# Mamba mixer with an expert stage on one core: a product delayed past the next operation, new orders on all engines, first columns through delta

## The chip, the cores and the metric

The kernel runs on 1 core of a Trainium2 chip. The metric is the time of one execution on the device in microseconds (us), as a median of several runs. All arithmetic is float32 but for a few one-hot gathers in the expert stage.

## The reference

The input x is (32, 256, 128). A mixer and an expert layer follow each other, each with a layer norm before and after and an addition to x. Only the mixer is touched by this change. Cut to what matters:

```python
combined = x @ in_proj_w                       # 128 -> 2 * 256
u, x_gate = split(combined, 2)
u = silu(depthwise_conv3(u) + conv_b)          # over time, SAME
delta, b, c = split(u @ x_proj_w, [256, 272])  # 256, 16 and 16 columns
delta = softplus(delta @ dt_proj_w + dt_proj_b)
a = -exp(A_log)                                # 256 x 16
for t in range(256):                           # h starts at 0
    h = exp(delta_t * a) * h + delta_t * b_t * u_t
    y_t = sum over the 16 states of h * c_t
y = (y + u * D_param) * silu(x_gate)
out = y @ out_proj_w
```

## The kernel before

**Tiling.** The 32 sequences are worked on in 16 pairs (`PAIRS`). A tile has 128 partitions and N = 512 columns: two sequences of 256 steps side by side. The 256 channels are two halves h of 128; for the recurrence they are laid out as 64 channels times two groups of eight states, so that a pair has 16 items (`ITEMS`), each with two states: a tile 128 x 1024 that holds four sequences in a row.

**One item.** ScalarE (ACT) makes the decay factors exp(a * delta) by two activations (`decays`, L497) from `dup`, the copy of delta that DMAs spread over the partitions. GpSimd (POOL) makes the inputs delta*u*b (`times_b`, L677); for the four items 2, 3, 8 and 9 TensorE (PE) does, by transposes of `prod` (`fill`, L383). VectorE (DVE) scans (`scan`, L739). The states are multiplied by c on DVE (`times_c`, L748) or on POOL (L686; the table `ON_POOL` says which items). PE adds the products up in the bank `yp` (`sums(step)`, L351, one for two items), and DVE multiplies by the gate (`gate`, L763). Since the scan runs across sequence borders, the factor at each sequence's first step must be 0: ACT writes zeros there (`first_columns`, L482 and L493).

**Buffers.** Factors or inputs lie in three PSUM buffers (`da`, table `BUFFER`) and in a ring of 8 SBUF tiles (`states`). The middle PSUM buffer is lent once a pair to the softplus of the next pair.

**The next pair's inputs** are made beside the current pair's scans, in one PSUM bank `mp`: `DELTA0`, `DELTA1`, `BC`, `OUT` (of the pair before), `BT`, `Z0`, `Z1`, `CONV0`, `T0`, `T1`, `CONV1`. Each is a `project` on PE and an `evacuate` on ACT. The softplus goes around the engines: exp and +1 on ACT, `lost` on DVE (L753), `log` on ACT (L545), four matmuls on PE (`softplus`, L359 and L361), a copy on ACT (L549), then delta*u on DVE (`inputs`, L757). SyncE then spreads delta, delta*u and the rows of b and c by DMA (`spread`).

**Order.** Nothing is scheduled by a program: each engine has a function `body(n, ...)` that lists its operations of pair n by hand, called for pair 0, in a loop over pairs 1 to 12, and for pairs 13 to 15. All engines are joined by counting semaphores, so a listed operation waits for its operands and whatever stands behind it waits with it. On DVE most products stand right behind their own scan:

```python
                scans(7)
                c(7)
                scans(8)
                c(8)
                scans(9)
                c(9)
                if not last:
                    inputs(n + 1, 1 - par)
```

Ahead of pair 0, `turn(q)` on PE and `turned(q)` on ACT transpose the normed x of four pairs each, for q = 0 to 3; `write_whole` (L368) then writes the middle PSUM buffer once.

## Time and profile before

| | |
|---|---|
| median of 3 runs | 1345.49 us (1344.47 to 1346.88) |
| time of the profiled execution | 1343.1 us |
| its span | 1341.3 us |
| mean granted TensorE clock | 0.95 of full |
| first scan of the mixer starts | 76.00 us |
| last gate of the mixer starts | 862.41 us |

The span goes from the first to the last instruction of the profiled execution. A start is counted from the span's start. The mixer's recurrence fills the stretch between the last two rows of the table; the expert layer, with the same code in both kernels, comes after it. An engine that is busy all the time is not proof of a bound by itself: one has to see which engine never waits.

### The profile page before, as it was taken

The page shows a single profiled execution, that of the slowest core. Times are in us where ns is not written, and L with a number is a line of the kernel's source. Part 1 is how long each engine was busy: PE and PEld are TensorE (multiplying, and loading weights), DVE is VectorE, ACT ScalarE, POOL GpSimd, SP SyncE. Part 2 cuts the span into 40 slices and gives each one's busy share as a digit, 9 for nine tenths or more (in the row PEclk, how much of TensorE's full clock was granted, in tenths as well). Part 3 has the DMA queues.
Part 4 walks back from the last instruction along what each step waited for, and adds up shares of the span by engine and source line. Part 5 has one row for each costly group of instructions (what it writes and reads, how often), then busy time and mean ns, then how long its engine had stood idle before and what let it go on. Part 6 is the DMA issues. An engine that isn't in the chain of part 4 may idle for free. (4 is left out here: it accounts for less than half of the span.)

```text
span 1341.3 us, 17233 instructions
## 1 busy us (share of the span) xinstructions
PE 1124.2 (84%) x4904; PEld 574.4 (43%) x4904; DVE 1071.5 (80%) x1399; ACT 970.3 (72%) x1876; POOL 894.5 (67%) x492
## 2 busy tenths in 40 slices
PE   3678898888898898888889886556998899999896
PEld 2333333333342342333333332144755336666695
DVE  6469999999999999999999999785483952222288
ACT  3677798788889879879879876355433966666786
POOL 0168999999999999999999999622011776000066
PEclk9989999999999999999999988867998999999998
DMA  5627446455535635734745654200000001111013
GB/s 166 146 48 156 88 117 146 109 114 125 139 84 125 152 71 125 171 69 116 166 90 116 143 113 125 75 0 1 1 1 24 0 1 35 35 47 35 12 33 95
DMA packets 48493, 114.52 MB, mean 85 GB/s; under 512 B 5824, under 2 KB 20928, under 8 KB 42304
## 3 DMA queue, kind: packets, MB, share of 16 engines
q1 hardware_dynamic: 46864, 112.62, 35.5%
q10 hardware_dynamic: 1584, 1.36, 0.3%
q8 instruction: 21, 0.34, 0.1%
q14 instruction: 24, 0.20, 0.0%
HBM read 75.16 MB, written 5.24 MB: 60 GB/s over the span
## 5 line engine op out<-in xcount | busy, mean ns | idle before, releaser
L677 POOL TENSOR_TENSOR states<-b_dup,dup 128x1024 f32<-128x1024 f32 x192 | 450.7, 2367 | 61.6 <-DMA dup<-dd 57.1
L686 POOL TENSOR_TENSOR states<-states,X 128x1024 f32<-128x1024 f32 x128 | 301.6, 2361 | 49.7 <-DVE states L739 49.7
L351 PE MATMUL yp<-states,fold 128*64 128x512 f32 x1024 | 258.5, 629 | 17.0 <-DVE states L748 16.5
L739 DVE TENSOR_TENSOR_SCAN states<-da,states 128x1024 f32<-128x1024 f32 x112 | 250.7, 2272 | 19.2 <-ACT da L497 19.2
L497 ACT ACTIVATE da<-dup,decay 128x510 f32<-128x510 f32 x384 | 246.5, 686 | 5.1 <-DVE states L739 5.1
L739 DVE TENSOR_TENSOR_SCAN da<-da,states 128x1024 f32<-128x1024 f32 x80 | 182.5, 2281 | 0.6 <-POOL states L677 0.6
L748 DVE TENSOR_TENSOR states<-da,X 128x1024 f32<-128x1024 f32 x128 | 156.7, 1225 | 6.7
L351 PEld LDWEIGHTS yp<-states,fold 128*64 128x64 f32 x1024 | 65.2, 142 | 181.1 <-issue 139.5
L1663 DVE TENSOR_TENSOR hx<-glx,upx 128x512 f32<-128x512 f32 x64 | 41.3, 684 | 126.6 <-ACT glx L1628 118.2
L1852 POOL TENSOR_SCALAR put<-row_t,slot_i,slot_w 128x256 f32<-128x256 f32 x25 | 31.1, 1246 | 146.5 <-PE yss L1734 146.5
L297 PE MATMUL mp<-xhT,w_conv 128*128 (+1 forms) x192 | 93.1, 621 | 25.3 <-ACT prod L526 23.7
L739 DVE TENSOR_TENSOR_SCAN da<-states,da 128x1024 f32<-128x1024 f32 x48 | 109.4, 2280 | 3.5 <-PE da L383 1.8
L526 ACT ACTIVATE prod<-mp,b_col 128x256 f32<-128x256 f32 x256 | 96.7, 492 | 5.8 <-PE mp L323 5.6
L1636 ACT ACTIVATE XG<-dpx 32x512 f32 (+1 forms) x96 | 56.5, 588 | 40.4 <-PE dpx L1601 39.6
L497 ACT ACTIVATE states<-dup,decay 128x510 f32<-128x510 f32 x128 | 84.4, 708 | 0.0
L383 PE MATMUL da<-ident,prod 128*128 128x128 f32 x512 | 70.6, 282 | 9.9 <-DVE states L748 6.4
L383 PEld LDWEIGHTS da<-ident,prod 128*128 128x128 f32 x512 | 57.6, 144 | 45.7 <-issue 18.9
L297 PEld LDWEIGHTS mp<-xhT,w_conv 128*128 128x128 f32 x192 | 34.5, 193 | 83.1 <-issue 43.2
L309 PE MATMUL mp<-uz,w_delta 128*128 128x512 f32 x128 | 63.2, 617 | 7.1 <-ACT uz L629 3.5
L1601 PEld LDWEIGHTS dpx<-wd,hx 128*128 128x128 f32 x512 | 62.0, 192 | 14.8 <-issue 14.8
L1591 PE MATMUL gpx<-XG,wg 128*128 (+1 forms) x128 | 65.5, 593 | 1.1 <-PEq L1399 1.1
L1592 PE MATMUL upx<-XG,wu 128*128 (+1 forms) x128 | 65.3, 592 | 0.0
(200 smaller groups left out, 2045.8 us busy)
## 6 DMA issues: line engine op xcount, KB each, us to landing
dup<-dd SPq DMA_DIRECT2D x128, 256.0 KB, 7.7
X<-bc_rows SPq DMA_DIRECT2D x64, 512.0 KB, 8.2
b_dup<-bc_rows SPq DMA_DIRECT2D x32, 768.0 KB, 8.1
out<-X SPq DMA_DIRECT2D x3, 1024.0 KB, 5.1
wg<-in_wgT SPq DMA_DIRECT2D x16, 128.0 KB, 2.1
wu<-in_wuT SPq DMA_DIRECT2D x16, 128.0 KB, 2.2
wd<-in_wdT SPq DMA_DIRECT2D x16, 128.0 KB, 2.3
bc_rows<-bcf SPq DMA_DIRECT2D x16, 64.0 KB, 1.6
```

The source lines that it names most:

```text
L297: last = nc.tensor.matmul(mp[:].rearrange("p (b t) -> p b t", b=2), w_conv[:, tap, h * P:(h + 1) * P], xhT[:, bass.ds(2 * m, 2), tap:tap + ...
L309: last = nc.tensor.matmul(mp[:], w_delta[:, c, h * P:(h + 1) * P], u[:, c, :], start=(c == 0), stop=(c == 1))
L351: last = nc.tensor.matmul(yp[64 * i:64 * i + 64, :], fold[:], states[:, (2 * step + i) % RING, s, :], start=False, stop=(q == 3 and s == S ...
L383: last = nc.tensor.transpose(da[:, BUFFER[i], s, c * P:(c + 1) * P], prod[:, c, s, 2 * h + g].rearrange("p k d -> p (k d)"), ident[:])
L497: ins = nc.scalar.activation(factors[:, s, :].rearrange("p (b t) -> p b t", b=2)[:, :, 1:S], src[:, :, 1:S], ACT.Exp, scale=decay[:, col:c ...
L526: last = nc.scalar.activation(prod[:, c, s, :, sh, :], mp[:, 2 * P * k:2 * P * (k + 1)].rearrange("p (g d) -> p g d", d=64), ACT.Copy, sca ...
L677: nc.gpsimd.tensor_tensor(states[:, i % RING], b_dup[:, par, s0:s0 + SPI, :], dup[:, par, 1, h, g, :].unsqueeze(1).broadcast_to([P, SPI, N ...
L686: nc.gpsimd.tensor_tensor(states[:, i % RING], states[:, i % RING], c_dup[:, par, s0:s0 + SPI, :], ALU.mult).then_inc(hc_pool, 1)
L739: nc.vector.tensor_tensor_scan(to.rearrange("p s t -> p (s t)"), factors.rearrange("p s t -> p (s t)"), inputs.rearrange("p s t -> p (s t) ...
L748: nc.vector.tensor_tensor(states[:, i % RING], da[:, BUFFER[i]], c_dup[:, par, s0:s0 + SPI, :], ALU.mult).then_inc(hc_dve, 1)
L1591: nc.tensor.matmul(gp[:, h], wg[:, par, h * P:(h + 1) * P], x, start=True, stop=True).then_inc(gp_ready, 1)
L1592: nc.tensor.matmul(up[:, h], wu[:, par, h * P:(h + 1) * P], x, start=True, stop=True).then_inc(up_ready, 1)
```

## The change

- The table `ON_POOL` changes from (0, 2, 4, 5, 6, 10, 11, 14) to (0, 2, 4, 5, 6, 8, 12, 15): both engines keep eight products a pair, and the product of the last item, 15, now is POOL's.
- All products on DVE but that of item 7 (in the first pair that of item 3 too) get another operation between scan and product. `inputs` moves behind scan 10, `gate(n, par, 0)` right behind `inputs`.
- Zeros are no longer written to the first columns. Instead the first step of each sequence in delta gets the value 2.9e12 (`far`), so that the exponential of it times a negative number is 0. For this `decay` is clamped from below ahead of its exponential, and the exponentials of a factor cover 512 columns without a gap. The write to delta is one more small activation a pair, which waits for the copy ahead of it.
- The second convolution goes from PSUM through Silu; the large Silu covers three of four tiles (128x1536 for 128x2048).
- Ahead of pair 0, the stages T0 and T1 move between the transposes. `CONV0` of pair 1 is evacuated behind items 0 and 1. ACT waits for `write_whole` by `bank_set`.
- PE, ACT and POOL get new lists in `body`.

**DVE, first pair, items 7 to 12, before.** L739 is a scan (listed as SCALAR_TENSOR_TENSOR), L748 a product with c, L757 `inputs`, L763 `gate`:

```order
L739 SCALAR_TENSOR_TENSOR da<-da,states 128x1024
L748 TENSOR_TENSOR states<-da,X 128x1024
L739 SCALAR_TENSOR_TENSOR da<-states,da 128x1024
L748 TENSOR_TENSOR states<-da,X 128x1024
L739 SCALAR_TENSOR_TENSOR da<-states,da 128x1024
L748 TENSOR_TENSOR states<-da,X 128x1024
L757 TENSOR_TENSOR dd<-da,uz 128x1024
L739 SCALAR_TENSOR_TENSOR states<-da,states 128x1024 x2
L763 TENSOR_TENSOR uz<-yp,uz 128x512
L739 SCALAR_TENSOR_TENSOR da<-da,states 128x1024
L748 TENSOR_TENSOR states<-da,X 128x1024
```

The same place in the changed kernel, items 7 to 12 (each line number is two higher):

```order
L741 SCALAR_TENSOR_TENSOR da<-da,states 128x1024
L750 TENSOR_TENSOR states<-da,X 128x1024
L741 SCALAR_TENSOR_TENSOR states<-states,da 128x1024
L741 SCALAR_TENSOR_TENSOR da<-states,da 128x1024
L741 SCALAR_TENSOR_TENSOR da<-da,states 128x1024
L759 TENSOR_TENSOR dd<-da,uz 128x1024
L765 TENSOR_TENSOR uz<-yp,uz 128x512
L750 TENSOR_TENSOR states<-da,X 128x1024 x2
L741 SCALAR_TENSOR_TENSOR da<-da,states 128x1024
L741 SCALAR_TENSOR_TENSOR states<-da,states 128x1024
```

Scans 8, 9 and 10 now follow each other, `inputs` and the gate come after them, and the products of items 9 and 10 stand behind the gate.

**ACT, from the first delta copy to the first factors, before.** L567 is `turned`, L526 the evacuation of T0 and T1, L508 that of Z0 or Z1, L506 that of CONV0, L497 the factors:

```order
L549 ACTIVATE dd<-da 128x1024
L517 ACTIVATE b_col<-mp 128x16
L567 ACTIVATE xhT<-da 128x2x256 x4
L508 ACTIVATE uz<-mp 128x512
L567 ACTIVATE xhT<-da 128x2x256 x4
L508 ACTIVATE uz<-mp 128x512
L567 ACTIVATE xhT<-da 128x2x256 x4
L526 ACTIVATE prod<-mp,b_col 128x4x64 x16
L506 ACTIVATE uz<-mp,conv_b 128x512
L493 ACTIVATE da<-zeros 128x4
L497 ACTIVATE da<-dup,decay 128x2x255 x2
```

Now:

```order
L547 ACTIVATE dd<-da 128x1024
L549 ACTIVATE dd<-far 128x4
L515 ACTIVATE b_col<-mp 128x16
L524 ACTIVATE prod<-mp,b_col 128x4x64 x8
L567 ACTIVATE xhT<-da 128x2x256 x4
L506 ACTIVATE uz<-mp 128x512
L524 ACTIVATE prod<-mp,b_col 128x4x64 x8
L567 ACTIVATE xhT<-da 128x2x256 x4
L506 ACTIVATE uz<-mp 128x512
L567 ACTIVATE xhT<-da 128x2x256 x4
L495 ACTIVATE da<-dup,decay 128x512 x4
```

The two blocks of eight (T0, T1) now stand ahead of the last transposed tiles, and the factors of items 0 and 1 follow those tiles directly.

**PE, first pair, around the softplus, before.** L383 is `fill`, L316 BT, L359 and L361 the softplus, L302 Z0 or Z1, L351 `sums`:

```order
L383 MATMUL da<-ident,prod 128x128 x8
L316 MATMUL mp<-ident,bcf 128x32 x4
L359 MATMUL da<-dd,neg_ident 128x512
L361 MATMUL da<-dd,ident 128x512
L359 MATMUL da<-dd,neg_ident 128x512
L361 MATMUL da<-dd,ident 128x512
L383 MATMUL da<-ident,prod 128x128 x8
L302 MATMUL mp<-xhT,w_z 128x512
L351 MATMUL yp<-states,fold 64x512 x4
```

Now:

```order
L385 MATMUL da<-ident,prod 128x128 x8
L361 MATMUL da<-dd,neg_ident 128x512
L363 MATMUL da<-dd,ident 128x512
L361 MATMUL da<-dd,neg_ident 128x512
L363 MATMUL da<-dd,ident 128x512
L385 MATMUL da<-ident,prod 128x128 x8
L318 MATMUL mp<-ident,bcf 128x32 x4
L353 MATMUL yp<-states,fold 64x512 x4
L304 MATMUL mp<-xhT,w_z 128x512
L353 MATMUL yp<-states,fold 64x512 x4
```

BT moved behind the second `fill`, and `sums(2)` ahead of Z0.

```diff
-        ON_POOL = (0, 2, 4, 5, 6, 10, 11, 14)
+        ON_POOL = (0, 2, 4, 5, 6, 8, 12, 15)
...
@@ PE, ahead of the pairs
             project(BT, 0, 0, before(BT))
+            project(T0, 0, 0, before(T0))
             turn(1)
             project(Z0, 0, 0, before(Z0))
+            project(T1, 0, 0, before(T1))
             turn(2)
             project(Z1, 0, 0, before(Z1))
             turn(3)
             pe.wait_ge(tp_free, PAIRS)
-            write_whole(da[:, SOFT])
-            project(T0, 0, 0, before(T0))
-            project(T1, 0, 0, before(T1))
+            write_whole(da[:, SOFT]).then_inc(bank_set, 1)
@@ PE, body
                 fill(n, first, 2)
+                fill(n, first, 3)
+                ahead(DELTA0)
                 if not first:
                     sums(n - 1, 1 - par, 7)
-                fill(n, first, 3)
-                ahead(DELTA0)
+                ahead(DELTA1)
                 sums(n, par, 0)
-                ahead(DELTA1)
+                ahead(BC)
                 sums(n, par, 1)
-                ahead(BC)
                 if not first:
                     output(n - 1, 1 - par, place(n, OUT))
                 fill(n, first, 8)
-                ahead(BT)
                 if not last:
                     softplus(n + 1)
                 fill(n, first, 9)
+                ahead(BT)
+                sums(n, par, 2)
                 ahead(Z0)
-                sums(n, par, 2)
+                sums(n, par, 3)
                 ahead(Z1)
-                sums(n, par, 3)
                 conv_ahead(CONV0)
@@ ACT, decays
-                    if (first and j < 0) or i == AFTER_SOFT or on_pe(j % ITEMS) or not on_pool(j % ITEMS):
-                        nc.scalar.activation(first_columns(factors), zeros[:], ACT.Copy)
...
-                    ins = nc.scalar.activation(factors[:, s, :].rearrange("p (b t) -> p b t", b=2)[:, :, 1:S], src[:, :, 1:S],
-                                               ACT.Exp, scale=decay[:, col:col + 1])
+                    ins = nc.scalar.activation(factors[:, s, :], dup[:, par, 0, h, g, :], ACT.Exp, scale=decay[:, col:col + 1])
@@ ACT, evacuate
-                    last = nc.scalar.activation(uz[:, 1 - par, 2 + h, :], mp[:], ACT.Identity, bias=conv_b[:, h:h + 1])
+                    kind = ACT.Silu if h and not is_at(m, 0) else ACT.Identity
+                    last = nc.scalar.activation(uz[:, 1 - par, 2 + h, :], mp[:], kind, bias=conv_b[:, h:h + 1])
@@ ACT, softplus
-                nc.scalar.activation(delta, soft(m), ACT.Copy).then_inc(delta_ready, 1)
+                nc.scalar.activation(delta, soft(m), ACT.Copy).then_inc(delta_copied, 1)
+                act.wait_ge(delta_copied, m + 1)
+                nc.scalar.activation(first_columns(delta), far[:], ACT.Copy).then_inc(delta_ready, 1)
@@ ACT, body, from the factors of item 7 on
                 factors(7)
+                if not last:
+                    log(n + 1)
+                factors(8)
                 if not first:
                     evacuate(OUT, n - 1, 1 - par, place(n, OUT))
-                if not last:
-                    log(n + 1)
-                factors(8, 9)
-                ahead(BT)
+                factors(9)
                 if not last:
                     softplus(n + 1)
+                factors(10)
+                ahead(BT)
                 ahead(Z0)
-                factors(10)
                 ahead(Z1)
-                factors(11, 12, 13)
+                factors(11, 12)
                 if not is_at(n, PAIRS - 2, PAIRS - 1):
                     evacuate(CONV0, n + 2, par, place(n, CONV0))
+                factors(13)
+                ahead(T0)
                 factors(14)
-                ahead(T0)
+                ahead(T1)
                 factors(15)
-                ahead(T1)
@@ DVE, body, now
+                scans(0, 1, 2)
                 c(1)
+                scans(3)
                 if not first:
                     gate(n - 1, 1 - par, 1)
                 c(3)
                 scans(4, 5, 6)
                 if not last:
                     lost(n + 1)
                 scans(7)
                 c(7)
+                scans(8, 9, 10)
                 if not last:
                     inputs(n + 1, 1 - par)
                 gate(n, par, 0)
+                c(9, 10)
+                scans(11, 12)
+                c(11)
+                scans(13, 14)
+                c(13, 14)
+                scans(15)
...
@@ POOL, body, now
+                b(0, 1)
                 if not first:
+                    times_c(n - 1, 1 - par, 0, 15)
                 c(0)
+                b(4, 5, 6)
                 c(2)
+                b(7)
+                c(4, 5)
+                b(10)
+                c(6)
+                b(11)
+                c(8)
+                b(12, 13, 14)
+                c(12)
                 b(15)
```

## Rows read from the trace of the kernel before

**Rows 1.** Windows: us, busy PE, PEld, DVE, ACT, POOL, clock, DMA; pairs 0, 7

```profile
76.00:129.40 53.40, 44.13 (x148) 18.36 (x146) 48.09 (x28) 43.59 (x84) 44.97 (x20) 0.90 0.45 100
421.80:470.60 48.80, 43.21 (x170) 17.70 (x168) 48.38 (x30) 40.92 (x78) 46.63 (x21) 0.97 0.52 119
```

**Rows 2.** DVE's timeline: start, duration, instruction, [idle before, releaser]

```profile
467.12 2.27 DVE L739 TENSOR_TENSOR_SCAN da<-da,states 128x1024 f32<-128x1024 f32 x1
469.42 1.23 DVE L748 TENSOR_TENSOR states<-da,X 128x1024 f32<-128x1024 f32 x1
470.56 2.28 DVE L739 TENSOR_TENSOR_SCAN states<-da,states 128x1024 f32<-128x1024 f32 x1
472.76 2.27 DVE L739 TENSOR_TENSOR_SCAN da<-da,states 128x1024 f32<-128x1024 f32 x1
475.14 1.23 DVE L748 TENSOR_TENSOR states<-da,X 128x1024 f32<-128x1024 f32 x1
476.28 0.68 DVE L763 TENSOR_TENSOR uz<-yp,uz 128x512 f32<-128x512 f32 x1
```

**Rows 3.** POOL's groups in pair 7: busy, mean ns of one, idle before them

```profile
L686 POOL TENSOR_TENSOR states<-states,X 128x1024 f32<-128x1024 f32 x8 | 18.8, 2360 | 2.2 <-DVE states L739 2.2
```

**Rows 4.** Groups of the whole span: the first-column writes

```profile
L493 ACT ACTIVATE da<-zeros 128x4 f32<-128x4 f32 x129 | 23.3, 180 | 34.7 <-DVE dd L757 21.8 <-DVE states L748 11.4 <-DVE states L739 1.4
```

**Rows 5.** Timelines of DVE, ACT and PE around the softplus of one pair

```profile
489.08 1.20 DVE L753 SCALAR_TENSOR_TENSOR dd<-da,dd 128x1024 f32<-128x1024 f32 x1
...
490.31 1.01 ACT L545 ACTIVATE da<-da 128x1024 f32<-128x1024 f32 x1 [0.26 <-DVE dd L753]
...
495.11 1.03 ACT L549 ACTIVATE dd<-da 128x1024 f32<-128x1024 f32 x1 [1.08 <-PE da L361]
...
490.23 1.07 PE L316 MATMUL mp<-ident,bcf 32*128 32x32 f32 x8
491.37 1.12 PE L359 MATMUL da<-dd,neg_ident 128*128 128x512 f32 x2
...
494.90 1.04 PE L383 MATMUL da<-ident,prod 128*128 128x128 f32 x8
495.78 1.02 PE L302 MATMUL mp<-xhT,w_z 128*128 x2
496.73 1.94 PE L351 MATMUL yp<-states,fold 128*64 128x512 f32 x8
```

**Rows 6.** Timeline of PE: the wait that comes before a slow stretch

```profile
457.74 0.66 PE L323 MATMUL mp<-ident,dd 128*128 128x128 f32 x4 [2.12 <-ACT uz L506]
...
459.24 3.53 PE L351 MATMUL yp<-states,fold 128*64 128x512 f32 x8
```

**Rows 7.** Timelines of ACT, PE and DVE ahead of the first scan

```profile
58.96 0.60 ACT L567 ACTIVATE xhT<-da 128x512 f32<-128x512 f32 x1 [0.42 <-PE da L394]
62.07 3.03 ACT L526 ACTIVATE prod<-mp,b_col 128x256 f32<-128x256 f32 x8 [2.51 <-PE mp L323]
...
74.00 0.69 ACT L506 ACTIVATE uz<-mp,conv_b 128x512 f32<-128x512 f32 x1 [5.12 <-PE mp L297]
...
59.61 1.98 PE L368 MATMUL da<-uz,ident 128*128 128x512 f32 x4 [0.69 <-ACT xhT L567]
...
68.93 5.03 PE L297 MATMUL mp<-xhT,w_conv 128*128 128x512 f32 x6 [3.12 <-ACT prod L526]
...
48.78 1.23 DVE L757 TENSOR_TENSOR dd<-da,uz 128x1024 f32<-128x1024 f32 x1 [5.95 <-ACT dd L549]
...
76.00 2.29 DVE L739 TENSOR_TENSOR_SCAN states<-da,states 128x1024 f32<-128x1024 f32 x1 [17.78 <-ACT da L497]
```

**Rows 8.** DVE's timeline in the last pair: a wait, the last scan, the last gate

```profile
830.92 2.30 DVE L739 TENSOR_TENSOR_SCAN da<-da,states 128x1024 f32<-128x1024 f32 x1 [0.57 <-POOL states L677]
...
855.47 2.27 DVE L739 TENSOR_TENSOR_SCAN da<-da,states 128x1024 f32<-128x1024 f32 x1
862.41 0.69 DVE L763 TENSOR_TENSOR uz<-yp,uz 128x512 f32<-128x512 f32 x1 [3.41 <-PE yp L351]
```

More of the change, by code:

```diff
@@ L180, in mamba @@
         block = ctx.enter_context(nc.Block())
+        LEAST, FAR = -24.0, 2.9e12
         STAGES = DELTA0, DELTA1, BC, OUT, BT, Z0, Z1, CONV0, T0, T1, CONV1 = range(11)
-        BEFORE = (CONV0, CONV1, DELTA0, DELTA1, BC, BT, Z0, Z1, T0, T1)
+        BEFORE = (CONV0, CONV1, DELTA0, DELTA1, BC, BT, T0, Z0, T1, Z1)
         before = BEFORE.index
@@ L491, in decays @@
                         free(act, n - 1, j + ITEMS)
-                    if (first and j < 0) or i == AFTER_SOFT or on_pe(j % ITEMS) or not on_pool(j % ITEMS):
-                        nc.scalar.activation(first_columns(factors), zeros[:], ACT.Copy)
-                src = dup[:, par, 0, h, g, :].rearrange("p (b t) -> p b t", b=2)
                 for s in range(SPI):
                     col = (2 * h + g) * NSP + s0 + s
-                    ins = nc.scalar.activation(factors[:, s, :].rearrange("p (b t) -> p b t", b=2)[:, :, 1:S], src[:, :, 1:S],
-                                               ACT.Exp, scale=decay[:, col:col + 1])
+                    ins = nc.scalar.activation(factors[:, s, :], dup[:, par, 0, h, g, :], ACT.Exp, scale=decay[:, col:col + 1])
                 ins.then_inc(da_ready, 1)
@@ L573, in _ @@
             act.wait_ge(eps_ready, 1)
+            act.wait_ge(far_set, 1)
             inverse(0, 0, QT)
@@ L594, in _ @@
             evacuate(BT, 0, 0, before(BT))
+            evacuate(T0, 0, 0, before(T0))
             turned(1)
             evacuate(Z0, 0, 0, before(Z0))
+            evacuate(T1, 0, 0, before(T1))
             turned(2)
@@ L599, in _ @@
             turned(3)
-            evacuate(T0, 0, 0, before(T0))
-            evacuate(T1, 0, 0, before(T1))
-            evacuate(CONV0, 1, 1, len(BEFORE))
             act.wait_ge(tp_free, PAIRS)
             act.wait_ge(decay_ready, 2)
-            act.wait_ge(zeros_set, 1)
+            act.wait_ge(bank_set, 2)
             def body(n, par, uses, first, last):
@@ L619, in body @@
                 factors(0, 1)
+                if first:
+                    evacuate(CONV0, 1, 1, len(BEFORE))
+                factors(2)
                 if last:
-                    factors(2)
                     act.wait_ge(mp_free, place(n - 1, T1) + 1)
@@ L625, in body @@
                     no = len(BEFORE) + 1 if first else place(n - 1, CONV1)
+                    act.wait_ge(mp_free, no)
+                    nc.scalar.activation(uz[:, par, 0:3, :], uz[:, par, 0:3, :], ACT.Silu).then_inc(silu_done, 1)
                     evacuate(CONV1, n + 1, 1 - par, no)
-                    factors(2)
-                    act.wait_ge(mp_free, no + 1)
-                    nc.scalar.activation(uz[:, par, :, :], uz[:, par, :, :], ACT.Silu).then_inc(silu_done, 1)
                 nc.scalar.preload_act_table_set(LOG_EXP)
@@ L634, in body @@
                 ahead(DELTA0)
-                factors(4, 5)
+                factors(4)
                 ahead(DELTA1)
@@ L818, in scans, with c @@
                         scan(n, i)
-                def c(i):
-                    times_c(n, par, uses, i)
-                if not first:
-                    times_c(n - 1, 1 - par, 0, ITEMS - 1)
-                scans(0, 1)
+                def c(*items):
+                    for i in items:
+                        times_c(n, par, uses, i)
+                scans(0, 1, 2)
                 c(1)
+                scans(3)
                 if not first:
                     gate(n - 1, 1 - par, 1)
-                scans(2, 3)
                 c(3)
```

38 lines of the change are left out of this document (8 added, 30 removed).

## The prediction

> **What bounds it now.** I read the page first: DVE, ACT, PE and POOL all show nines in the middle of the span, so a share decides nothing. Next the windows by pair [rows 1]: pair 7 lasts 48.8 us, in which DVE is busy 48.38, POOL 46.63, PE 43.21 and ACT 40.92; pair 0 lasts 53.4 with the same DVE work. Then the timelines of that stretch. On DVE no instruction has an idle time before it, so **DVE paces the pairs**: its order and the distance from one start to the next are the time. POOL waits 2.2 us a pair, always for a scan [rows 3], so it follows DVE and has some 2 us of slack. Scan 0 of pair 7 starts at 421.8, that of pair 8 at 470.56 [rows 1, 2], 48.75 apart, and so through all pairs but the first.
>
> In DVE's timeline the reader is to see a small thing [rows 2]. A scan starts 2.20 us after the scan before it (470.56 to 472.76), less than its own 2.27 of duration, since the two overlap. A product behind its own scan starts 2.30 (467.12 to 469.42) or 2.38 (472.76 to 475.14) after it: it waits for the scan's end. A product is followed after 1.14. A pair has eight products behind their own scans; over 2.20 they cost 0.10 to 0.19 each, 1.06 together.
>
> **The change, part by part.**
>
> *Gaps on DVE.* Seven of eight products get something between them and their scan; item 7 keeps its gap (0.19). 1.06 - 0.19 = 0.87 us a pair goes, and no DVE instruction is added or dropped: 48.75 - 0.87 = 47.88. The Trainium skill speaks against this (VectorE: DVE Perf Modes, Rules for kernel authors): chained operations drain the pipe regardless, so one should reduce the number of operations, not semaphores. By that rule this term is 0 (a rival below). Rows 2 disagree with the rule, with 2.20 against 2.38; by the rows the term stands.
>
> *New waits on DVE.* I laid the new lists out with the start distances of the trace, from scan 0 at 0: `lost` at 18.3 us, scan 9 6.85 after it, scan 10 9.05, `inputs` 11.25, gate 12.4, scan 11 15.3. What they wait for starts at `lost` too. From rows 5: `lost` at 489.08, log at 490.31 (+1.23), PE's softplus at 491.37 (+2.29), second `fill` at 494.90 (+5.82), done by 495.78 (+6.70), ACT's copy at 495.11 (+6.03). *Scan 9* needs that `fill`: about 6.85, a tie. Before, product 8 and a gap lay in between and gave it 8.1. *Scan 10* needs its factors, now behind the copy, its wait and the new small write: 6.03 + 1.03 + 0.15 + 1.3 = 8.5, 0.5 to spare. *The gate* needs `sums(3)`: 6.70 + BT 1.0 + sums 1.9 + Z0 0.95 + sums 1.94 + 0.05 = 12.55 [rows 5], some 0.2 late. *Scan 11*'s factors stand on ACT behind Z1, which PE starts at 12.45: 12.45 + 1.1 + 0.5 + 1.3 = 15.4, late by 0.1, but the gate's delay already covers that. These waits don't add up; the largest counts: **0.2 a pair**. Bounds: 0 if each tie is won; at the upper end 1.6 more in a pair in which PE's clock falls inside the chain, for eight `sums` matmuls took 3.53 us in place of 1.94 at the lower level of the clock [rows 5, 6]. I take 0.2, since that fall came behind a wait of PE of 2.12 us for the evacuation of CONV0, and in the new order I find none above 1.6. So 48.75 - 0.87 + 0.2 = 48.08, and **14 pairs (1 to 14) give 14 x 0.67 = 9.4 us**.
>
> *POOL.* 20 operations of 2.33, 46.6 a pair. Product 15 now waits for the last scan of the pair before, product 12 for scan 12; laid out likewise these two waits are 0.8 and 0.7, 46.6 + 1.5 = 48.1, as DVE. POOL's inputs come 3 us or more ahead of their scans. Cost 0; bounds 0 and 0.7 a pair (POOL again idle 2.2, which makes 48.8).
>
> *ACT.* Twelve first-column writes a pair of 0.18 [rows 4], half hidden, go; the large Silu loses a quarter of its columns; one small write and one wait come. ACT is busy 40.92 of 48.8, so this is worth 0 by itself. Exponentials over 512 for 510 columns: nothing. Tightest are the factors of items 14 and 5 (0.2 and 0.3 to spare); a miss would be of that size.
>
> *DMA.* SyncE's list is the same. `inputs` comes 18.6 us ahead of the next scan 0, as before; the b rows and delta land as they did. 0.
>
> *Start.* Before, ACT ends the last transposed block at 58.96 + 0.60 = 59.56, then come `write_whole` (1.98), T0 and T1 with 3.03 us on ACT each and a wait of PE, CONV0 (5.03 at the lower clock) and its evacuation; scan 0 starts at 76.00 [rows 7]: 16.4 us. Now only `write_whole` and the first factors stand there, 1.98 + 1.2 = 3.2. T0 and T1 push the blocks back: T0 must wait for `inputs` (48.78 + 1.23), 1.6 us later than ACT went on before, two evacuations 5.7, T1's round over PE 0.7, less 2.6 for seven waits like that of 0.42 [rows 7] which they fill: 5.4. Scan 0 at 59.56 + 5.4 + 3.2 = 68.2, **7.8 earlier**. Bounds: 4 (a stretch of lower clock on the way, and no wait filled) and 9.
>
> *Pair 0.* It lasts 53.4, 4.65 over a later pair [rows 1], for waits for factors and `fill`. Laid out anew, scan 2 waits 1.2 for its `fill` behind CONV1 and scan 5 0.95 for factors behind DELTA1: 2.1 remain, 2.6 go, with 0.67 as above **3.3**. PE had the lower clock for parts of this pair (0.90 mean), and what starts a pipeline has such waits: I **give back 1.7**, one stretch on the path. Bounds 0 and 5.
>
> *Last pair.* Eight products in place of seven stand ahead of the last scan, +1.14; six gaps, -0.77; the wait of 0.57 for POOL [rows 8], gone. The last product is now POOL's, 2.36 for 1.23 [rows 3, 2]: +1.13. From last scan to last gate 6.94 [rows 8] grows to 8.1. Together **+0.9**.
>
> *Behind the mixer* the code is the same; its clock may fall otherwise, 1 us either way.
>
> Sum against the profiled execution's 1343.1: -9.4 - 7.8 - 3.3 + 1.7 + 0.9 = -17.9, 1325.2. The median of the runs stands 2.4 above the profiled time: **1327.6**.
>
> **Rivals.**
> 1. *Nothing from the gaps.* DVE may need the time between two operations in any case, so that a product costs the same wherever it stands. Then only start, pair 0 and end are left, -7.8 - 2.6 + 1.7 + 0.9 = -7.8, 1337.7. Against it: 2.20 next to 2.38 [rows 2]. 0.07. This is what the Trainium skill's rule named above (VectorE: DVE Perf Modes, Rules for kernel authors) would make of the change.
> 2. *POOL paces.* It keeps 2.2 us of waits [rows 3] beside its 46.6 of work, and a pair stays at 48.8: also 1337.7. Against it: its new waits come to 1.5. 0.07.
> 3. *The start gains nothing*: T0, held by `inputs`, pushes the blocks back by as much as is saved behind them: 1327.6 + 7.8 = 1335.4. Against it: 16.4 us stand there to be replaced by 3.2. 0.05.
> 4. *PE's chain from log to gate paces in half the pairs*, since the lower clock falls into it: 7 x 1.6 = 11.2, 1338.8. For it: such a stretch is in some seven pairs today, hidden behind work that never was close; now three things hang on PE within 0.2. 0.09.
> 5. *Slower.* The same chain, the lower clock in it in every pair and two waits of the new lists beside it (the first-column write ahead of item 10's factors, Z1 ahead of item 11's): 1.6 + 0.4 = 2.0 a pair more, 28: 1355.6. From 17.9 / 14 = 1.3 us more a pair on it is slower than before. For it: gate, scan 9 and scan 11 used to have 1 to 5 us of slack. Against it: no PE wait as long as today's 2.12. 0.04.
> 6. *Every tie won, no lower clock at the start*: 1327.6 - 2.8 - 1.7 = 1323.1. 0.08.
>
> **Numbers.** The forecast has 0.60, within 1323 to 1332. About 0.2% (2.7 us) is what a measurement of this kernel can tell from no change. Faster 0.94 (all but rival 5 and a tail), same 0.02, slower 0.04. The range takes in the bounds of the start and rivals 1, 2, 3 and 6: 1321 to 1338; rivals 4 and 5 lie outside.
>
> **What would show it.** Right: first scan near 68; gates 48.1 apart; DVE idle 0.1 to 0.3 a pair, released by PE ahead of scan 9 or the gate; products after another operation start 2.20 behind a scan; POOL idle 1.5 a pair for scans 12 and 15; last gate some 18 us earlier. Wrong: gates still 48.7 apart with no idle time on DVE (rival 1), DVE idle above 1 us a pair for PE (rivals 4, 5), POOL's inputs as releasers, or a first scan after 72.

## The result, and the profile after

| | before | changed |
|---|---|---|
| median of the runs | 1345.55 us (1339.35 to 1348.56) | 1337.4 us (1331.6 to 1348.22) |
| time of the profiled execution | 1343.1 us | 1338.06 us |
| `inputs` of pair 0 starts | 48.78 us | 47.50 us |
| first scan | 76.00 us | 72.50 us |
| last gate | 862.41 us | 855.35 us |

The ratio is 0.995, with a 95% interval of 0.9935 to 0.9964: by the medians 8 us faster, where the forecast was 18. The time lies inside the range, but less than half of the gain came. The first scan at 72.50 is also one of the prediction's own signs of being wrong ("a first scan after 72"). Single executions of one kernel lie 9 to 17 us apart at most, so a profile alone shows where time goes, and the medians how much.

Windows of the changed kernel, with the columns of rows 1: pair 0, and one later period of 48.6 us, which starts 10.7 us ahead of scan 0 of pair 7:

```profile
72.50:124.80 52.30, 43.09 (x150) 17.18 (x150) 47.64 (x27) 41.05 (x70) 44.13 (x19) 0.97 0.46 101
405.70:454.30 48.60, 42.32 (x169) 17.44 (x168) 48.03 (x29) 39.62 (x68) 46.46 (x20) 1.00 0.54 120
```

A pair takes 48.6 us for 48.75. DVE's busy time fell by 0.35, and the pair by no more than 0.2. So DVE must wait somewhere. Its timeline in one pair, scans 4 to 6 and then from `lost` on (L755 is `lost`, L741 a scan, L750 a product, L759 `inputs`, L765 the gate):

```profile
428.01 2.28 DVE L741 TENSOR_TENSOR_SCAN states<-da,states 128x1024 f32<-128x1024 f32 x1
430.47 4.47 DVE L741 TENSOR_TENSOR_SCAN states<-da,states 128x1024 f32<-128x1024 f32 x2 [0.18 <-ACT da L495]
434.86 1.20 DVE L755 SCALAR_TENSOR_TENSOR dd<-da,dd 128x1024 f32<-128x1024 f32 x1
...
439.51 2.28 DVE L741 TENSOR_TENSOR_SCAN states<-states,da 128x1024 f32<-128x1024 f32 x1
441.76 2.30 DVE L741 TENSOR_TENSOR_SCAN da<-states,da 128x1024 f32<-128x1024 f32 x1
443.96 2.27 DVE L741 TENSOR_TENSOR_SCAN da<-da,states 128x1024 f32<-128x1024 f32 x1
446.15 1.21 DVE L759 TENSOR_TENSOR dd<-da,uz 128x1024 f32<-128x1024 f32 x1
447.57 0.69 DVE L765 TENSOR_TENSOR uz<-yp,uz 128x512 f32<-128x512 f32 x1 [0.21 <-PE yp L353]
448.17 2.35 DVE L750 TENSOR_TENSOR states<-da,X 128x1024 f32<-128x1024 f32 x2
450.52 2.30 DVE L741 TENSOR_TENSOR_SCAN da<-da,states 128x1024 f32<-128x1024 f32 x1
452.73 2.27 DVE L741 TENSOR_TENSOR_SCAN states<-da,states 128x1024 f32<-128x1024 f32 x1
454.91 1.20 DVE L750 TENSOR_TENSOR states<-da,X 128x1024 f32<-128x1024 f32 x1
456.02 4.66 DVE L741 TENSOR_TENSOR_SCAN da<-da,states 128x1024 f32<-128x1024 f32 x2
460.59 2.33 DVE L750 TENSOR_TENSOR states<-da,X 128x1024 f32<-128x1024 f32 x2
```

Product 11 starts 2.18 us behind its neighbour (452.73 to 454.91) and is followed after 1.11: the gap is gone, as forecast. But small waits have come, and the rows print only two of them as idle, at less than their size. The others show in the distances. Scan 9 comes 2.25 behind scan 8 for 2.20; the gate 1.42 behind `inputs` for 1.12; scan 11 2.35 behind the two products, which run E5 below shows as 2.26; scans 13 and 14 as a couple take 4.66 for 4.47. Earlier in the pair scan 5 comes 2.46 behind scan 4 for 2.19 (428.01 to 430.47), held by its factors. Together 0.05 + 0.30 + 0.09 + 0.19 + 0.27 = **0.90 us a pair**, where I had put 0.2.

PE's and ACT's timelines of the same stretch answer to rows 5 (L543 log, L361 softplus, L385 `fill`, L353 `sums`, L304 Z0 and Z1, L495 factors, L504 CONV0, L524 T0):

```profile
437.15 1.13 PE L361 MATMUL da<-dd,neg_ident 128*128 128x512 f32 x2 [0.57 <-ACT da L543]
...
440.69 1.04 PE L385 MATMUL da<-ident,prod 128*128 128x128 f32 x8
...
445.58 1.94 PE L353 MATMUL yp<-states,fold 128*64 128x512 f32 x8
447.45 1.13 PE L304 MATMUL mp<-xhT,w_z 128*128 x2
```

```profile
448.61 0.60 ACT L506 ACTIVATE uz<-mp 128x512 f32<-128x512 f32 x1 [2.33 <-PE mp L304]
449.11 2.51 ACT L495 ACTIVATE da<-dup,decay 128x512 f32<-128x512 f32 x4
452.24 0.69 ACT L504 ACTIVATE uz<-mp,conv_b 128x512 f32<-128x512 f32 x1 [0.62 <-PE mp L299]
452.83 1.29 ACT L495 ACTIVATE da<-dup,decay 128x512 f32<-128x512 f32 x2
454.05 3.02 ACT L524 ACTIVATE prod<-mp,b_col 128x256 f32<-128x256 f32 x8
456.91 1.35 ACT L495 ACTIVATE da<-dup,decay 128x512 f32<-128x512 f32 x2
```

From `lost` (434.86) the chain runs over softplus, `fill` and `sums(3)` to the gate at +12.71; I had 12.55. From there it goes on over Z1, factors 11 and 12, a wait of 0.62 for CONV0, and T0 to the factors of item 14, which begin at +22.05 and end at +23.4. The prediction counted them among those with 0.2 to spare. That wait of ACT is what a reader should look at: item 14's factors stand behind it.

The start, DVE first, then POOL, ACT and PE (L780 are the layer norm's operations on x, "norms" from here on, here the last sixteen; L680 POOL's inputs, L370 `write_whole`):

```profile
57.07 8.28 DVE L780 TENSOR_SCALAR dup<-X,mv,rstd 128x128 f32<-128x128 f32 x16 [2.89 <-PE da L396]
72.50 2.29 DVE L741 TENSOR_TENSOR_SCAN states<-da,states 128x1024 f32<-128x1024 f32 x1 [7.15 <-ACT da L495]
```

```profile
57.44 4.76 POOL L680 TENSOR_TENSOR states<-b_dup,dup 128x1024 f32<-128x1024 f32 x2 [55.75 <-DMA dup<-dd]
```

```profile
66.56 0.60 ACT L567 ACTIVATE xhT<-da 128x512 f32<-128x512 f32 x1 [0.85 <-PE da L396]
71.17 2.52 ACT L495 ACTIVATE da<-dup,decay 128x512 f32<-128x512 f32 x4 [4.01 <-PE da L370]
```

```profile
67.21 3.78 PE L370 MATMUL da<-uz,ident 128*128 128x512 f32 x4 [0.69 <-ACT xhT L567]
```

Counted from `inputs`, which itself moves from run to run, the first scan came at 25.0 us (before 27.2; forecast 68.2 - 48.78 = 19.4). So 1.3 of the 3.5 us by which it came earlier are only an earlier `inputs`. The last sixteen norms took 8.28 us. The sixteen ahead of them took 4.20; in the kernel before, all 32 took 8.30. Beside the last sixteen POOL made its first two products, which before began at 58.82, after the last norm. The last sixteen by the length of one:

```profile
L780 DVE TENSOR_SCALAR dup<-X,mv,rstd x16: 331/333/2389, 57.1 to 65.0; 128x128 f32<-128x128 f32 x16
```

Shortest, median and longest are 331, 333 and 2389 ns. In the trace two of the sixteen took 2.39 and 2.38 us, the first from 57.59 and the second from 59.90, while POOL's two products ran; the other fourteen took 0.33 to 0.35. The two are 4.1 us longer than usual, and that is the difference between 8.28 and 4.20. And `write_whole` ran at the lower level of the clock, 3.78 us for 1.98 [rows 7].

At the end, last gate and what follows it (rows 8):

```profile
847.62 2.28 DVE L741 TENSOR_TENSOR_SCAN states<-da,states 128x1024 f32<-128x1024 f32 x1
855.35 0.69 DVE L765 TENSOR_TENSOR uz<-yp,uz 128x512 f32<-128x512 f32 x1 [5.45 <-PE yp L353]
861.05 1.65 DVE L1154 BATCH_NORM_STATS2 st<-xhT 128x6 f32<-128x128 f32 x8 [5.01 <-PEq L79]
```

```profile
856.19 3.75 PE L336 MATMUL mp<-w_out,uz 128*128 128x128 f32 x16 [0.88 <-DVE uz L765]
```

The sum by terms, on the profiled executions, in us:

| term | forecast | measured |
|---|---|---|
| pairs 1 to 14 | -9.4 | -2.8 (14 x 0.2) |
| start | -7.8 | -3.5 (-2.2 counted from `inputs`) |
| pair 0 | -3.3 + 1.7 | -1.0 (53.37 to 52.33) |
| last pair | +0.9 | +0.2 (scan 0 to last gate, 50.65 to 50.89) |
| behind the mixer | 0 | +2.1 |
| together | -17.9 | -5.0 |

### The profile page after: what moved, and what is told of

It is laid out like the page before. It is cut to its first block and busy times, and to the rows that moved or that the text cites. A ratio compares the mean times of both kernels' runs of the same rounds, so it can differ in the third digit from the quotient of the medians.

```text
span 1336.3 us, 17096 instructions
## 1 busy us (share of the span) xinstructions
PE 1118.7 (84%) x4904; PEld 572.2 (43%) x4904; DVE 1070.8 (80%) x1399; ACT 944.6 (71%) x1699; POOL 893.8 (67%) x492
## 5 line engine op out<-in xcount | busy, mean ns | idle before, releaser
L680 POOL TENSOR_TENSOR states<-b_dup,dup 128x1024 f32<-128x1024 f32 x192 | 450.2, 2371 | 57.6 <-DMA dup<-dd 55.7
L353 PE MATMUL yp<-states,fold 128*64 128x512 f32 x1024 | 254.1, 618 | 11.6 <-DVE states L750 7.8
L495 ACT ACTIVATE da<-dup,decay 128x512 f32<-128x512 f32 x384 | 245.8, 708 | 21.4 <-DVE states L750 11.4
L741 DVE TENSOR_TENSOR_SCAN states<-da,states 128x1024 f32<-128x1024 f32 x96 | 215.6, 2274 | 10.4 <-ACT da L495 10.3
L741 DVE TENSOR_TENSOR_SCAN da<-da,states 128x1024 f32<-128x1024 f32 x96 | 219.2, 2285 | 0.9
L750 DVE TENSOR_TENSOR states<-da,X 128x1024 f32<-128x1024 f32 x128 | 152.2, 1210 | 1.7
L353 PEld LDWEIGHTS yp<-states,fold 128*64 128x64 f32 x1024 | 63.7, 138 | 167.6 <-issue 151.4
L524 ACT ACTIVATE prod<-mp,b_col 128x256 f32<-128x256 f32 x256 | 97.4, 516 | 3.2 <-PE mp L325 3.2
L495 ACT ACTIVATE states<-dup,decay 128x512 f32<-128x512 f32 x128 | 86.1, 734 | 0.2
L385 PE MATMUL da<-ident,prod 128*128 128x128 f32 x512 | 67.9, 276 | 10.7 <-DVE states L741 9.1
L741 DVE TENSOR_TENSOR_SCAN da<-states,da 128x1024 f32<-128x1024 f32 x32 | 73.3, 2289 | 1.8 <-PE da L385 1.7
L741 DVE TENSOR_TENSOR_SCAN states<-states,da 128x1024 f32<-128x1024 f32 x32 | 72.6, 2269 | 1.6 <-PE da L385 1.6
L385 PEld LDWEIGHTS da<-ident,prod 128*128 128x128 f32 x512 | 56.9, 141 | 36.0 <-DVE states L741 21.8
L506 ACT ACTIVATE uz<-mp 128x512 f32<-128x512 f32 x32 | 19.3, 603 | 68.5 <-PE mp L304 68.5
```

What stands on the lines that cost most here:

```text
L353: last = nc.tensor.matmul(yp[64 * i:64 * i + 64, :], fold[:], states[:, (2 * step + i) % RING, s, :], start=False, stop=(q == 3 and s == S ...
L385: last = nc.tensor.transpose(da[:, BUFFER[i], s, c * P:(c + 1) * P], prod[:, c, s, 2 * h + g].rearrange("p k d -> p (k d)"), ident[:])
L495: ins = nc.scalar.activation(factors[:, s, :], dup[:, par, 0, h, g, :], ACT.Exp, scale=decay[:, col:col + 1])
L524: last = nc.scalar.activation(prod[:, c, s, :, sh, :], mp[:, 2 * P * k:2 * P * (k + 1)].rearrange("p (g d) -> p g d", d=64), ACT.Copy, sca ...
L680: nc.gpsimd.tensor_tensor(states[:, i % RING], b_dup[:, par, s0:s0 + SPI, :], dup[:, par, 1, h, g, :].unsqueeze(1).broadcast_to([P, SPI, N ...
L741: nc.vector.tensor_tensor_scan(to.rearrange("p s t -> p (s t)"), factors.rearrange("p s t -> p (s t)"), inputs.rearrange("p s t -> p (s t) ...
```

## Experiments

The theory after the traces: (A) in the start POOL's first products block DVE's norms ("the collision" from here on), and (B) in the pairs DVE's own distances fell as forecast, but a ring of work through ACT and PE, from `lost` to the factors of item 14 and on to those of item 5, holds DVE at 48.57. The rivals: the start is set by the clock or by the place of T0 and T1; the gaps give nothing; ACT's amount of work is the bound. "E1" and so on are the runs in their order; a time is the median of its runs, a pair the mean distance of the gates.

**E1, the changed kernel once more.**

> The changed kernel itself, as the measure for the others on the same chip. Its trace on record has the first scan at 72.5 us, pairs 48.55 us apart in the mean, and the last gate at 855.4. Every theory expects the same again within 0.3 us in the mixer at a full clock, and about 0.995 of the kernel before.

1336.28 us, ratio 0.9946 (0.9927 to 0.9964). First scan 25.06 us behind `inputs`, norms 8.35, a pair 48.54. The pattern repeats.

**E2, POOL starts later.**

```diff
 POOL, body
+                if first:
+                    pool.wait_ge(xh_ready, TILES)
                 b(0, 1)
```

> GpSimd's first two input products wait until VectorE has normed all 64 blocks. Theory A (the start lost its gain because the last 16 norms, tensor_scalar on SBUF, took 8.3 us beside GpSimd's products in place of 4.2 alone, and PE's last turns and so the first factors hang on them): norms take 4.2 us again, none over 0.4 us, and the first scan starts 3.5 to 4.5 us earlier, near 68.5; the total falls by about 4. Theory B (the start is held by T0's and T1's round trips and by PE's lower clock, the norms only follow): the norms start no earlier and the first scan stays at 71 to 73.

```profile
59.93 4.19 DVE L782 TENSOR_SCALAR dup<-X,mv,rstd 128x128 f32<-128x128 f32 x16 [2.88 <-PE da L396]
70.28 2.29 DVE L743 TENSOR_TENSOR_SCAN states<-da,states 128x1024 f32<-128x1024 f32 x1 [6.16 <-ACT da L495]
```

The norms take 4.19 us, the first scan comes 19.9 us behind `inputs` (50.37), 5.1 sooner, and the transposed blocks end 16.4 us behind it, where the prediction's working had 16.2. The lag of the norms is POOL's. It is not all of the 5.1 us: `write_whole` took 1.98 us here and 3.78 in the changed kernel. Runs E4 to E7 below start as the changed kernel does, with norms of 7.2 to 8.4 us, and have `write_whole` at 1.98; their first scan comes 21.6 to 22.9 us behind `inputs`. E5's row:

```profile
71.12 1.98 PE L370 MATMUL da<-uz,ident 128*128 128x512 f32 x4 [0.69 <-ACT xhT L567]
```

E7 has its norms at the same place behind `inputs` as the changed kernel and needs 22.9: about 3 us for the norms and 2.1 for the lower clock. Whether the longer norms bring on the lower clock is not shown. It came in three of the seven runs with them (the changed kernel, E1, E9) and in none of the others.

Yet E2's median is 1336.12 us, ratio 0.9948 (0.9922 to 0.9974), that of E1. The profiled execution was 1333.67. E10 comes back to this.

**E3, T0 and T1 behind the last transpose again**, as in the kernel before, all else as changed.

```diff
 PE, ahead of the pairs (ACT's list likewise)
-            project(T0, 0, 0, before(T0))
             turn(1)
             project(Z0, 0, 0, before(Z0))
-            project(T1, 0, 0, before(T1))
...
             write_whole(da[:, SOFT]).then_inc(bank_set, 1)
+            project(T0, 0, 0, before(T0))
+            project(T1, 0, 0, before(T1))
```

> T0 and T1 go back behind the last turn, as in the kernel before; the rest stays as changed. Theory A: the norms are then through before GpSimd starts, at 4.2 us for 16; ACT evacuates T1 until about 68.9 as before and can go straight on to the factors, since CONV0 now is evacuated behind them: first scan near 70.2, that is 2 us earlier than in the changed kernel. Theory B (moving T0 and T1 was itself the gain of the start): first scan at 74 to 76 again.

1336.85 us, ratio 0.9961 (0.9935 to 0.9988), no different from E1. The first scan comes 21.3 us behind `inputs`, sooner than in the changed kernel, but scan 2 then waits 3.77 us for PE's `fill` (1.61 in the changed kernel). The norms were all but over (56.73) when POOL began (56.53). In the profiles the first gate comes 56.8 us behind `inputs` here, 59.8 in E1 and 52.9 in E2. So beside POOL's collision the move of T0 and T1 earns nothing; without the collision it gains 4 us in the profile, which E2's median does not show.

**E4, DVE's products directly behind their scans again**, in the changed kernel, with products 3, 9 and 10 ahead of the gates.

```diff
 DVE, body (its core)
-                scans(8, 9, 10)
+                scans(8, 9)
+                c(9)
+                scans(10)
+                c(10)
                 if not last:
                     inputs(n + 1, 1 - par)
                 gate(n, par, 0)
-                c(9, 10)
-                scans(11, 12)
+                scans(11)
                 c(11)
```

> Only VectorE's list: seven products stand right behind their own scan again (the table of products and all other lists stay). Theory R (a ring through ACT and PE paces the pair now: from lost over the softplus, Z1, CONV0, T0, T1, Silu, DELTA1 to the factors of item 5): the gaps of 0.1 come back, 0.7 to 0.9 us a pair, and eat the present waits of 0.85; pairs stay within 0.2 us of 48.55. Theory D (VectorE paces and its waits add to it): pairs grow by 0.7 to 0.9, to 49.3, and the total by 10 us or more.

1377.9 us, ratio 1.0248 (1.0218 to 1.0277), slower than before by much more than either theory gave it. Pairs alternate between 52.0 and 50.4, and DVE waits for factors of ACT (17 us between 120 and 800 us) and for `fill` (12 us). Two products ahead of `inputs` and the gate delay both by over 2 us, and PE and ACT, whose lists were made for the other order, wait in turn. The edit moved more than the gaps, so it does not weigh them; E7 and E12 do.

**E5, ACT's wait for CONV0 filled.**

```diff
 ACT, body
                 ahead(Z0)
+                factors(11)
                 ahead(Z1)
-                factors(11, 12)
+                factors(12, 13)
                 if not is_at(n, PAIRS - 2, PAIRS - 1):
                     evacuate(CONV0, n + 2, par, place(n, CONV0))
-                factors(13)
                 ahead(T0)
```

> The changed kernel with ACT's list moved in one place of the pair: the factors of item 11 ahead of Z1's evacuation (now behind it), those of items 12 and 13 ahead of CONV0's (13 now behind it). Ring theory (a pair is paced by the chain from lost over log, PE, Z1, CONV0 and T0 on ACT to the factors of item 14, and on to scan 5; DVE has 0.85 us of waits a pair): ACT's wait of 0.62 us for PE ahead of CONV0's evacuation is filled, DVE's waits ahead of scan 11 (0.10) and scan 14 (0.19) go, the gate's (0.30) stays, and a pair takes 48.2 to 48.3 instead of 48.57: 4 to 5 us less in all, about 1332. Rival (DVE's own distances pace the pair, and the waits shown are noise of the records): 48.57 as before, 1336. Second rival (Z1's later evacuation holds CONV0 on PE and hence T0, so that what is won is lost again): 48.5 to 48.8, scan 14 still waits.

```profile
445.58 0.69 DVE L765 TENSOR_TENSOR uz<-yp,uz 128x512 f32<-128x512 f32 x1 [0.21 <-PE yp L353]
446.19 2.35 DVE L750 TENSOR_TENSOR states<-da,X 128x1024 f32<-128x1024 f32 x2
448.45 2.29 DVE L741 TENSOR_TENSOR_SCAN da<-da,states 128x1024 f32<-128x1024 f32 x1
...
453.94 4.47 DVE L741 TENSOR_TENSOR_SCAN da<-da,states 128x1024 f32<-128x1024 f32 x2
```

1331.63 us, ratio 0.9903 (0.9886 to 0.992); 48.27 us a pair. Scan 11 starts 2.26 behind the products, the couple 13 and 14 takes 4.47, the gate's wait stays. 0.09 + 0.19 = 0.28, and most pairs went from 48.58 to 48.30. Theory B's chain is confirmed with its size.

**E6, half of T1's evacuations left out** (ACT has 1.5 us less to do a pair; inputs of items 8 and 9 are partly old data).

```diff
 ACT, evacuate, stages T0 and T1
-                    for k in range(2):
+                    for k in range(2 if stage == T0 or is_at(m, 0) else 1):
```

> The changed kernel, but ACT leaves out half of the evacuations of T1 (one of two blocks of four, 1.5 us a pair) in all pairs but the first, so that the inputs of items 8 and 9 are partly old data. Ring theory: the chain behind the factors of item 14 (T1, factors 15, 0 to 2, table, Silu, CONV1, DELTA0, DELTA1, factors 5) is 1.5 us shorter, DVE's wait of about 0.2 ahead of scan 5 goes, those of the gate, scans 11 and 14 (0.6) stay: a pair of 48.35 to 48.45, some 2 to 3 us less in all. If ACT's amount of work paced the pair: 1.5 less a pair, 47.1, which DVE's 47.75 bounds. Rival (DVE's distances pace): 48.57 unchanged.

Nine periods lie between 48.1 and 48.3, so the wait of scan 5 (0.27) went as forecast; ACT's amount of work is not the bound. But the others take 49.0 to 49.8, and the median is 1337.87. In such a pair:

```profile
222.32 1.63 PE L385 MATMUL da<-ident,prod 128*128 128x128 f32 x8 [1.09 <-DVE states L741]
224.08 2.98 PE L311 MATMUL mp<-uz,w_delta 128*128 128x512 f32 x4
```

```profile
234.54 4.47 DVE L741 TENSOR_TENSOR_SCAN states<-da,states 128x1024 f32<-128x1024 f32 x2 [0.70 <-ACT da L495]
```

PE waited 0.15, 0.67 and 1.09 us within 10 us, then DELTA0 ran at the lower clock (2.98 for 1.98 us) and scan 5's factors came 0.70 late. This is a stretch of the kind that rival 4 feared, at another place (ahead of scan 5, not between log and gate), at 0.7 to 1.5 us a pair. An undisturbed period of the same run, 147 us later, has the same three waits and DELTA0 at 1.98 us, so these waits alone do not decide it. Pairs 1 to 14 of the changed kernel show none of it.

**E7, three of the seven gaps put back.**

```diff
 DVE, body
                 c(9, 10)
-                scans(11, 12)
+                scans(11)
                 c(11)
-                scans(13, 14)
-                c(13, 14)
+                scans(12, 13)
+                c(13)
+                scans(14)
+                c(14)
                 scans(15)
```

> The changed kernel with three of the seven gaps put back: products 11, 13 and 14 stand right behind their own scans again, inputs and the gate unmoved. DVE's own distances grow by 0.10 to 0.19 each, about 0.36 a pair, and scan 14 comes 1.3 us later in DVE's list. DVE-paces theory: pairs of 48.9, 5 us more in all, 1341. Ring theory: the growth is taken from DVE's waits ahead of scan 14 (0.19) and scan 5 (0.18), a pair of 48.55 to 48.65, at most 1 us more in all.

1337.13 us, 48.56 a pair, as without them. In the changed kernel, then, three gaps are worth nothing. Either they have no cost, or the waits take it up. The trace speaks for the second: scan 5 comes 2.20 behind scan 4 again, scan 13 no longer waits (0.27 and 0.19 less), and the three gaps cost 0.45. E12 puts it to the test.

**E8, the gaps alone, in the kernel before**: each product behind the next scan, all other lists and the table untouched.

```diff
 DVE, body of the kernel before (its core)
-                scans(7)
+                scans(7, 8)
                 c(7)
-                scans(8)
+                scans(9)
                 c(8)
-                scans(9)
+                scans(10)
                 c(9)
                 if not last:
                     inputs(n + 1, 1 - par)
-                scans(10, 11)
+                scans(11)
                 gate(n, par, 0)
```

> The kernel before with one part of the change alone: on DVE all eight products stand behind the scan after their own, lost, inputs and the gates stay in their places between the scans (inputs and lost one scan further apart); ACT, PE, POOL, the start and the table of products as before. Gap theory: DVE's own distances fall by 1.06 us a pair to 47.7; with no new wait that would be 15 us less in all, 1330. With the lists of the other engines as they were I expect part of it to be turned into waits: 47.9 to 48.5 a pair, 1333 to 1342. Rival 1 of the prediction (nothing from the gaps): products cost the same wherever they stand, pairs of 48.75, 1345.

1455.28 us, ratio 1.0794 (1.0745 to 1.0844): far outside every forecast. DVE's timeline, then ACT's (L497 are the factors, L493 the first columns ahead of them, L748 a product):

```profile
439.04 2.29 DVE L739 TENSOR_TENSOR_SCAN da<-states,da 128x1024 f32<-128x1024 f32 x1 [1.19 <-PE da L383]
...
444.00 2.29 DVE L739 TENSOR_TENSOR_SCAN states<-da,states 128x1024 f32<-128x1024 f32 x1 [1.55 <-ACT da L497]
...
450.08 2.29 DVE L739 TENSOR_TENSOR_SCAN states<-da,states 128x1024 f32<-128x1024 f32 x1 [1.55 <-ACT da L497]
```

```profile
442.48 0.18 ACT L493 ACTIVATE da<-zeros 128x4 f32<-128x4 f32 x1 [1.99 <-DVE states L748]
...
448.57 0.18 ACT L493 ACTIVATE da<-zeros 128x4 f32<-128x4 f32 x1 [4.17 <-DVE dd L757]
```

A pair is 55.05 us. ACT may write factors 10 only when product 8 has read its PSUM buffer, and those of item 11 when `inputs` has freed the lent one; a product that stands later gives its buffer back later. The change escapes this by giving item 8's product to POOL and by its new lists. So the gaps alone, with the other engines' lists as they were, cost far more than they give. Of the 109 us in the profile 92 lie in pairs 1 to 14 and 11 behind the mixer, where the code is the same; those 11 have no cause shown.

**E9, E5 again; E10, E5 with E2's wait of POOL.** Both on one chip.

> The kernel of run e5_act_fill once more, as what the next two are compared with on one chip: 48.31 us a pair, norms of the last two blocks 8.3 us beside POOL's first products, first scan 25 us after inputs, a median of 1331 to 1333.

> As e9_fill_again, but POOL waits for DVE's norms ahead of its first two products, as in run e2_pool_late. In the profile: norms 4.2 us, first scan 20 us after inputs, last gate 800.3 - 4 = 796 to 797 us after inputs, 5 us before that of e9. If the profile shows what all executions do, the median is 4 to 5 us lower as well, about 1327; in run e2_pool_late it was not lower than that of the changed kernel (1336.1 against 1336.3). If the port's contention costs its 5 us only when a profile is taken, or if something in the unprofiled runs takes it back, the median is that of e9 again, within 1.5 us.

1332.03 us (0.991, 0.9883 to 0.9937) and 1327.45 us (0.9873, 0.9846 to 0.9899). First scan 25.0 and 19.7 us behind `inputs`. The wait of POOL is worth 4.6 us in the median here, with no overlap of the two kernels' runs (1330.9 to 1334.8 against 1327.0 to 1329.3). In the two profiles `write_whole` again takes 3.78 and 1.98 us. Why E2 showed none of it against E1 stays open.

**E11, E10 with the factors of item 5 ahead of DELTA1.**

```diff
 ACT, body
-                factors(4)
+                factors(4, 5)
                 ahead(DELTA1)
                 if not last:
                     negative_exp(n + 1, place(n, DELTA1))
-                factors(5, 6)
+                factors(6)
```

> As e10_fill_pool, but ACT makes the factors of item 5 ahead of DELTA1's evacuation and the negated exponential (now behind them), into its wait of 0.94 us for PE. Ring theory: DVE's wait of 0.26 ahead of scan 5 goes, and what is left is the gate's 0.30: 48.05 to 48.1 us a pair, 3 to 3.5 us less in all than e10; lost still comes after one_more with over 1 us to spare. Rival (the factors of item 5 are held by their buffer or by the copies of delta, so the order changes nothing): 48.31. Second rival (the exponential comes too late and holds lost): a wait ahead of lost, 48.5 or more.

1323.12 us, ratio 0.9843 (0.9815 to 0.987): the fastest of all, 4.3 below E10; a pair is 48.02. Scans 4, 5 and 6 are now one row, and the gate alone is shown waiting:

```profile
421.87 6.64 DVE L743 TENSOR_TENSOR_SCAN states<-da,states 128x1024 f32<-128x1024 f32 x3
...
435.33 2.30 DVE L743 TENSOR_TENSOR_SCAN da<-states,da 128x1024 f32<-128x1024 f32 x1
...
441.13 0.69 DVE L767 TENSOR_TENSOR uz<-yp,uz 128x512 f32<-128x512 f32 x1 [0.21 <-PE yp L353]
```

48.02 less the waits of gate (0.30) and scan 9 (0.05) is 47.67, DVE's own distances. The changed kernel's 48.58 less 0.90 is 47.68. The account closes.

**E12, E11 with E7's three gaps**, on another chip than E11.

> The kernel of run e11_fill_pool_f5 (48.02 us a pair, whose only wait on DVE is the gate's of 0.30) with the three gaps of run e7_gaps3 put back: products 11, 13 and 14 right behind their own scans. In e7 this cost nothing (48.57 as without), which I laid to waits that took it up. Here those waits are gone. If the gaps are real distances of DVE, and only were hidden by the ring through ACT: 48.02 + 0.36 = 48.35 to 48.4 a pair, 4 to 5 us more in all than e11, about 1328. If the gaps cost nothing in themselves (rival 1 of the prediction): 48.02, 1323.

```profile
448.45 2.29 DVE L743 TENSOR_TENSOR_SCAN da<-da,states 128x1024 f32<-128x1024 f32 x1
450.77 1.22 DVE L752 TENSOR_TENSOR states<-da,X 128x1024 f32<-128x1024 f32 x1
451.91 2.28 DVE L743 TENSOR_TENSOR_SCAN states<-da,states 128x1024 f32<-128x1024 f32 x1
```

48.47 us a pair, 0.45 more, 0.15 for each gap (2.32 and 1.14 for 2.20 and 1.11). So the gaps are real: hidden in E7, paid in full here. The median is 1333.24 us, 10.1 above E11, more than the 14 x 0.45 = 6.3 of the pairs. In the profiles the rest lies in pair 0 (1.7 us more from `inputs` to the first gate) and behind the mixer (480.7 us for 476.4), where the code is the same. In pair 0 the softplus on PE began at the lower clock (1.66 and 1.91 us for 1.13 and 1.02), and scan 9 waited 1.75 us for `fill`. Behind the mixer OUT took 3.75 us for 2.02; for the other 2.5 us I have no cause.

## Why the prediction missed by half

The measured 1337.4 lies beside the 1337.7 of rivals 1 and 2, and that is chance: the gaps did bring their gain, and POOL did not pace. The range reaches up to 1338 for these two rivals, and neither is what happened.

- **Gaps.** Right in kind, slightly low: DVE's own distances fell from 48.75 to 47.67, 1.08 for 0.87. Rival 1 is out, by E12. By the Trainium skill's rule (VectorE: DVE Perf Modes, Rules for kernel authors), as the prediction read it, this term would be 0; here the same operations cost 0.45 us a pair more or less by their places, and the measurement decides.
- **New waits: the step that failed.** "These waits don't add up; the largest counts: 0.2 a pair" gave 0.2; 0.90 came. They did add up: each of the waits counted above is a further delay behind those before it. Scan 9, the gate and scan 11, which the prediction had merged into one of 0.2, sum to 0.44. Two margins were wrong besides. The factors of item 14, put at 0.2 to spare, are late: ACT had to wait 0.62 us for CONV0 ahead of them. From `lost` to scan 14 the waits sum to 0.63, not 0.2. Those of item 5, put at 0.3 to spare, are 0.27 late, and as they come in the other half of the pair, after DVE has lost the first part, they add to it. E5 and E11 took these waits away one by one, 0.28 and then 0.28 (48.58, 48.30, 48.02). The rest, 0.35, is that of gate and scan 9, for which I had 0.2. This term alone is 14 x 0.7 = 9.8 us too small; the gaps gave 14 x 0.21 = 2.9 of it back.
- **Start: the other step that failed.** I gave each engine its own durations and left out that two of them run side by side. The new order brings POOL's first products over DVE's last norms. Without that the first scan comes 5.1 us sooner in E2's profile, and E10's median is 4.6 lower; about 3 of the 5.1 are the norms and about 2 a lower clock (E2). The trace shows two norms of 2.39 and 2.38 us among fourteen of 0.33 to 0.35. The Trainium skill states such a rule (SBUF — State Buffer, Who interferes with whom): a DVE instruction in a two-port mode and one of GpSimd exclude each other, and the one that issues second is blocked fully; `tensor_scalar` is among those that can enter such a mode. The trace agrees: two norms stretch to a POOL product's length, and POOL's two products hardly do (4.76 us; 4.67 in E2). With the collision gone the start took 19.9 and 19.7 us from `inputs`, against my 19.4. The stretch of lower clock in `write_whole`, 1.8 us, was in my bounds but not in the sum.
- **Pair 0 and last pair.** -1.0 for -1.6: scans 2 and 5 waited 1.61 and 1.02 us for the forecast 1.2 and 0.95. The 1.7 given back for the clock came as well: the softplus on PE ran at the lower level (its first two pairs of matmuls took 1.96 and 1.91 us, in a later pair 1.13 and 1.02), and scan 9 waited for the `fill` behind it:

```profile
101.81 2.29 DVE L741 TENSOR_TENSOR_SCAN da<-states,da 128x1024 f32<-128x1024 f32 x1 [1.75 <-PE da L385]
```

  The last pair gave +0.2 for +0.9, a size only.
- **Behind the mixer.** I allowed 1 us either way. 2.1 us were given back there; OUT ran at the lower clock (3.75 us; before, 2.02), which is 1.7 of them. E5's and E12's tails, 476.7 us with OUT at 2.02 and 480.7 with OUT at 3.75, show that this part moves by 4 us with the same code.
- **Clock in the chain.** The wait of 2.12 us went as foreseen, and the later period of the changed kernel has a clock of 1.00 for 0.97. Rival 4's mechanism came in pair 0 only (the 1.75 above), not in pairs 1 to 14. POOL waits 2.1 us a pair, not 1.5, but only since the pair is longer than forecast; rival 2 is out, as the pair fell to 48.02 with POOL's list of a pair untouched.
